# Row loads moved ahead of two parts of Wk, and the last tile's transposes moved to the start of SyncE's turn

**Trace summary.** The page is one execution under the profiler, slowest core; times in us unless marked ns, Lnnn a source line. Parts: engine busy times, 40 slices in busy tenths (PEclk is TensorE's granted clock), DMA queues, the critical chain, the costliest instruction groups (busy, mean ns, idle before and its releaser), DMA issues.

```text
span 337.0 us, 5272 instructions; the slowest of 8 cores (334.5 to 337.0 us)
## 1 busy us (share of the span) xinstructions
PE 320.1 (95%) x1599; PEld 153.0 (45%) x1630; DVE 194.6 (58%) x372; ACT 124.2 (37%) x233; POOL 78.3 (23%) x46
## 2 busy tenths in 40 slices
PE   7678999999999999999999999999999999999895
PEld 6223444444444444444455444444445444443343
DVE  1226934888610421413463488777877878778785
ACT  2223630444433011232264244344453444534670
POOL 0000500000000001000220144543445534352563
PEclk9999999999999999999999999999999999999999
DMA  6999899699742003840432345956757677577316
GB/s 172 311 343 337 155 167 242 189 206 283 166 72 116 2 0 93 211 139 0 66 95 62 64 104 149 191 131 165 128 147 201 124 190 91 157 189 123 98 63 249
DMA packets 56955, 50.47 MB, mean 150 GB/s; under 512 B 46560, under 2 KB 46816, under 8 KB 56928
## 3 DMA queue, kind: packets, MB, share of 16 engines
q1 hardware_dynamic: 54736, 45.95, 53.7%
q0 software_dynamic: 2192, 4.19, 6.6%
HBM read 31.52 MB, written 8.39 MB: 118 GB/s over the span
## 4 chain that ended last, share of the span: by engine, by line
PE 82%; DMA 9%; DVE 3%; SPq 3%; issue 2%; DVEq 0%
PE psF L411 25%; PE psF L497 17%; PE psF L513 15%; PE psBF L533 13%; PE psBF L479 8%; DMA x0i<-x 7%; PE psF L533 2%; DMA AT_sb<-A_sb 2%; DVE st L598 2%; SPq L280 1%; SPq L283 1%; PE psF L546 1%; DVE xnbuf L610 1%; DVE st L661 0%; SPq L316 0%
## 5 line engine op out<-in xcount | busy, mean ns | idle before, releaser
L513 PE MATMUL psF<-Vt,AT_sb 128*128 128x512 bf16 x263 | 60.5, 379 | 2.2 <-DMA AT_sb<-A_sb 1.8
L497 PE MATMUL psF<-xnT,QT 128*128 128x512 bf16 (+3 forms) x314 | 60.8, 346 | 0.3
L364 POOL TENSOR_TENSOR x1b<-x,bb_sb 128x1024 f32<-128x1024 f32 x15 | 35.2, 2349 | 109.0 <-DVE x L696 109.0
L411 PE MATMUL psF<-wv_sb,xnT 128*128 128x512 bf16 x252 | 55.4, 379 | 0.2
L533 PE MATMUL psBF<-wqt_sb,xqT 128*128 128x512 bf16 x205 | 47.0, 379 | 0.5 <-DVE xqT L800 0.3
L497 PEld LDWEIGHTS psF<-xnT,QT 128*128 128x128 bf16 x320 | 30.2, 98 | 30.5
L513 PEld LDWEIGHTS psF<-Vt,AT_sb 128*128 128x128 bf16 x272 | 25.9, 98 | 31.5 <-issue 2.2
L411 PEld LDWEIGHTS psF<-wv_sb,xnT 128*128 128x128 bf16 x256 | 25.1, 98 | 30.2
L661 DVE TENSOR_REDUCE st<-psF 128x1 f32<-128x1024 f32 (+7 forms) x24 | 21.5, 911 | 25.6 <-PE psF L497 19.7
L696 DVE SCALAR_TENSOR_TENSOR x<-psF,st,xr 128x512 f32<-128x512 f32 x32 | 23.4, 747 | 17.5 <-PE psF L513 16.3
L835 ACT CAST Vt<-psF 128x512 bf16<-128x512 f32 x32 | 18.5, 584 | 40.5 <-PE psF L411 40.5
(11 more groups left out here) (85 smaller groups left out, 278.0 us busy)
## 6 DMA issues: line engine op xcount, KB each, us to landing
xr<-x SPq DMA_DIRECT2D x16, 512.0 KB, 5.0
y<-outf SPq DMA_DIRECT2D x14, 512.0 KB, 3.2
xbuf<-x SPq DMA_DIRECT2D x13, 512.0 KB, 7.4
Vt<-wl SPq DMA_DIRECT2D x5, 768.0 KB, 10.7
xnT<-wl SPq DMA_DIRECT2D x3, 768.0 KB, 16.9
wv_sb<-wv POOLq DMA_DIRECT2D x8, 256.0 KB, 9.8
wqt_sb<-wqt POOLq DMA_DIRECT2D x1, 2048.0 KB, 9.5
xnT<-wr SPq DMA_DIRECT2D x3, 512.0 KB, 21.2
```

Source lines behind the costliest of these rows:

```text
L364: g.tensor_add(x1b_of(h)[:], x1[h % 2][:], bb[:]).then_inc(sem["s_x1b"], 1)
L411: ins = te.matmul(psG(g), lhsT, rhs, start=(kc == 0), stop=(kc == KC - 1))
L497: ins = te.matmul(psS[k][:, b:b + n], QT[:, kc * S + ti * 128: kc * S + (ti + 1) * 128], xnT[:, c0:c0 + n], start=(kc == 0), stop=(kc == K ...
L513: ins = te.matmul(psMM[:, sl * 512:(sl + 1) * 512], AT_sb[h % 2][:, jj, :], Vt[:, jj * D + sl * 512: jj * D + (sl + 1) * 512], start=(jj = ...
```

**Starting point.**

| | before |
|---|---|
| time, median of 3 runs (lowest to highest) | 341.31 us (339.55 to 343.35) |
| profiled execution: time, span of the slowest core | 339.01 us, 337.0 us |
| TensorE matmul busy | 320.1 us (95%) |
| VectorE, ScalarE, GpSimd busy | 194.6, 124.2, 78.3 us |
| TensorE's wait for VectorE's casts of weights (8 times) | 6.8 us |
| TensorE's wait for transposed exponentials (once) | 1.8 us |
| TensorE's wait for normalized rows (twice, L404) | 1.3 us |
| chain that ended last: TensorE, DMA, VectorE, SyncE's queue | 82%, 9%, 3%, 3% |

**Reference program.**

```
# x: (8, 2048, 1024) f32, one sequence per core
h = layernorm(x)                        # no gain, eps 1e-5
K, Q, V = h @ Wk, h @ Wq, h @ Wv        # 1024 x 1024 each
x = x + softmax(causal(Q @ K.T / 32)) @ V
h = layernorm(x)
s = max(max|h| per row, 1e-6) / 127
x = x + (clip(round(h / s)) @ weight_q.T) * s * weight_scale + bias
```

**Modification.** Of the loads in SyncE's queue, tile 0 and tile 1 go before part 2 of Wk's right half, and tile 2 before part 3. TensorE takes chunks 4 to 7 of the right half of Wm in two steps, VectorE and ScalarE get their statistics, casts and copies in an order that matches. In the last attention turn SyncE waits for the exponentials and issues their transposes as the first thing of the turn, ahead of the loads, transposes and stores that stood before them.

```diff
-            for p in range(4):
+            def load_right(p):
                 sy.dma_start(wrf[p], wr_h[p * 128:(p + 1) * 128, :]).then_inc(
                     sem[f"d_wr{p}"], 16)
+            load_right(0)
+            load_right(1)
             sy.dma_start(x0i[:], x0_h).then_inc(sem["d_x0"], 16)
-            for t in range(1, NT0):
-                load_rows(t)
+            load_rows(1)
+            load_right(2)
+            load_rows(2)
+            load_right(3)
+            load_rows(3)
...
+            def transpose_exps(i):
+                nch = ORDER[i] + 1
+                sy.wait_ge(sem["s_exp"], nhalf(i))
+                if i >= 2:
+                    sy.wait_ge(sem["s_av"], 2 * (i - 1))
+                sy.dma_start_transpose(AT_sb[i % 2][:, 0:nch, :],
+                                       A_sb[i % 2][:, 0:nch * 128]).then_inc(
+                    sem[f"d_AT{i % 2}"], 16)
             for it in range(NT + LAG + 1):
                 i, r, m, j = it, it - 1, it - LAGA - 1, it - LAG - 1
+                if i == NT - 1:
+                    transpose_exps(i)
                 if 0 <= r < NT:
                     tr = ORDER[r]
...
-                if i < NT:
-                    nch = ORDER[i] + 1
-                    sy.wait_ge(sem["s_exp"], nhalf(i))
...
+                if i < NT - 1:
+                    transpose_exps(i)
...
-            for kcs in ((0, 1), (2, 3), (4, 5, 6, 7)):
+            for kcs in ((0, 1), (2, 3), (4, 5), (6, 7)):
                 te.wait_ge(sem["s_wk"], 2 * KC + kcs[-1] // 2 + 1)
...
             copy_groups((1, 3, 5, 7))
-            for p in range(1, 4):
-                cast_right(p)
+            cast_right(1)
             stats(0)
-            for t in range(NT0):
-                if t + 1 < NT0:
-                    stats(t + 1)
-                normalize(t)
+            stats(1)
+            cast_right(2)
+            normalize(0)
+            stats(2)
+            cast_right(3)
+            normalize(1)
+            stats(3)
+            normalize(2)
+            normalize(3)
...
-            copy_groups((0, 2, 4, 6, 8, 9))
+            copy_groups((0, 2, 4, 6))
             rstd(0)
-            copy_groups((10,))
             rstd(1)
-            copy_groups((11, 12))
+            copy_groups((8, 9, 10, 11))
             rstd(2)
-            copy_groups((13,))
+            copy_groups((12, 13))
             copy_out(0)
             rstd(3)
```

**After the run.** The kernel now needs 0.83% more time.

| | before | changed |
|---|---|---|
| time, median of 22 runs each, side by side | 340.34 us | 343.20 us |
| lowest to highest | 339.06 to 343.35 us | 341.99 to 345.26 us |
| ratio, 95% interval | | 1.0083, 1.0062 to 1.0104 |
| profiled execution: time, slowest core's span | 339.01, 337.0 us | 342.72, 340.5 us |
| mean span of the 8 cores in it | 335.98 us | 339.40 us |

The changed kernel is 0.83% slower, which the interval puts clear of zero.

The account below looks back on a forecast made before the run. TensorE was taken to set the pace in both changed stretches. The front near zero and the end's losses made 1.3 us in all, giving 342.6 us, range 339.8 to 345.0.

Parts of the forecast that it names:

- The forecast of when those rows land: End: tile 14's residual rows, issued near 308.3 us, take 3.8 to 5.5 us and land between 312.1 and 313.8 us.
- the 2.74 us that were taken over from the kernel before: End: the last tile's transposes hold SyncE for 2.74 us, so tile 14's residual load goes out near 308.3 us.
- that term: End: late residual rows of tile 14 delay the last attention; 1.3 us counted in all, with the front near zero.
- the 0 to 1.6 us that were given: End: 0 to 1.6 us added before the last attention, which starts at 313 to 314.5 us, not at 312.87.
- slip a little more: End: the abs-max, rounding and transposes behind the residual come somewhat later; no separate size given.
- The front gains 1.3 and loses 1.1: nothing much: Start: earlier rows save TensorE's 1.3 us wait; late Wk parts cost about 0.7 and 0.4 us.
- 33.6 and 36.6 us were forecast: Start: Wk's part 2 lands near 33.6 instead of 30 us, part 3 near 36.6 instead of 31.6 us.
- 0.75 and 0.42 us, as forecast: Start: TensorE waits about 0.7 and 0.4 us for casts of Wk's last two quarters, wanted at about 33.7 and 36.3 us.
- That the queue can only trade one load for another: Start: earlier rows are paid for in the same DMA queue, some 1.5 us for 512 KB and 2.0 us for tile 0.

**Why the prediction was right, and where its sum was off.**

The forecast was 342.6 us, no change within 1% and slightly up: 1.3 us more than the 341.3 us that the kernel before had shown in three runs, all of it at the end, with the start near zero. Side by side the kernel took 343.2 us against 340.34 us, 2.86 us or 0.83% more. So size class and direction came true, but the sum found less than half of the increase, and that the times themselves lie 0.6 us apart is in part luck: it started from the median of three runs, which lies 1 us above that of all 22.

The main cause is the end of the kernel. SyncE issues its loads and DMA transposes in program order, and the change put the wait for the last tile's exponentials ahead of the load of the residual rows of the tile before it, tile 14. On the eight cores of the changed kernel that load went out at 306.7 to 309.1 us, where the kernel before had issued it at 295.6 to 298.1 us. On a core at full clock VectorE then waited 3.89 us for the rows, and TensorE waited 2.74 us for VectorE, because the last attention may not overwrite PSUM before the residual is out of it. The forecast described this and was right in the mechanism. Three runs show the cause. With the end of the change alone the kernel took 1.0053 times as long as before (1.0029 to 1.0078), about 1.8 us. With tile 14's rows put back in front of the transposes, TensorE no longer waited before the last attention, and no loss could be told from noise (1.0002, 0.9975 to 1.0028), though in the profile the end was still about 1 us longer. With the rows of the last tile, tile 15, issued early too, the kernel was faster than before (0.9965, 0.9941 to 0.9989).

The forecast of when those rows land was met by two errors that cancel. They were to land between 312.1 and 313.8 us, and on the eight cores they landed between 310.8 and 314.1 us (312.80 us on the slowest). But the transposes held SyncE for 1.22 to 1.24 us there and not for the 2.74 us that were taken over from the kernel before, and the start, which was to cost nothing, had made everything about 1.5 us later. With the end of the change alone the mean landing was 311.7 us.

The size of that term was a little low: 1.3 us were counted, about 1.8 us came. The wait before the last attention grew by 0.95 us as a mean of the cores, inside the 0 to 1.6 us that were given. But the forecast let the rounding behind it "slip a little more", and with the end of the change alone TensorE waited 0.73 us for it. That wait hangs on tile 14's late residual. Tile 15's rows, which also stood behind the transposes, add little in the changed kernel: VectorE waited for them on one core, 0.36 us. They set the limit once tile 14's rows are back in place: TensorE then waited 1.90 us for the rounding as a mean of the cores, and 0.33 us with tile 15's rows early too.

The step that failed is "The front gains 1.3 and loses 1.1: nothing much". With the start of the change alone, the first matmul of the queries, which ends the start, came at 46.84 us instead of 45.27 us and the median rose by 1.27 us (ratio 1.0030, 0.9996 to 1.0064). The gain was 0.2 us, not 1.3 us: TensorE's wait for normalized rows fell only from 1.18 to 0.98 us as a mean of the cores. The rows themselves did land earlier, tile 0 by 2.8 us, tile 1 by 2.4 us and tile 2 by about 1 us; the forecast took rows that land earlier for rows that are normalized earlier. It left out that ScalarE computes their reciprocal deviations in program order with its copies of Wm, and that cutting TensorE's last four chunks into two steps makes all six copies due in about the last 2 us. When the deviations alone were put ahead of those copies, the wait for normalized rows vanished and 0.47 us of waits for ScalarE's copies-out took its place; the time showed no gain that could be told from noise.

The loss at the start was 1.55 us, not 1.1 us: TensorE's waits for casts of Wk rose from 0.12 to 1.67 us. With the parts of Wk left in place and only TensorE's steps and ScalarE's order changed, there was no such wait. In this half the mechanism was right, and so were the landings: with the start of the change alone the two parts moved back landed at 33.5 and 36.8 us as means of the cores, where 33.6 and 36.6 us were forecast, and on one core of the changed kernel the waits were 0.75 and 0.42 us, as forecast. The sum was read off the slowest core, which begins the right half of Wm at 28.48 us; the mean core begins at 28.05 us and so waits longer for the same landing. The casts also start about a quarter of a microsecond after the landing, where VectorE still has row statistics to finish.

That the queue can only trade one load for another was right. In the changed kernel, loads ran at 311 to 351 GB/s between 26 and 30 us on the eight cores, with the DMA engines 0.96 to 1.04 busy. The Trainium skill, page "DMA: Bandwidth & Descriptors", section "Specifications", gives about 358 GB/s as the limit of HBM for one core; the trace agrees, though over so short a stretch the rate is rough (with the start of the change alone one core shows 372 GB/s from 22 to 26 us). There was no spare rate from which rows could come early without holding up Wk.

For the end, the same page of the Trainium skill states in its section "Queues, rings and completion order" that each DMA engine consumes the descriptors of a ring in ring order, though a later one may finish its write first. The trace agrees as far as it shows: on all eight cores tile 14's rows, issued 1.3 us after the transposes, landed 1.2 to 3.3 us after them. The larger part of the delay is the issue itself, about 10 us later than before with the end of the change alone.

Start and end add up. The two halves alone give 1.0030 and 1.0053, together 1.0083, which is the ratio of the whole; with intervals of 0.002 to 0.0034 to either side, that it fits to the last digit is chance.

**What to carry to other kernels.**

Moving an issue to the front of an in-order queue moves its wait as well: list everything that now stands behind that wait, and ask for each when it is needed. An issue that waits for late data belongs behind the loads that are ready to go, and a wait removed pays only if the next chain, here residual, rounding and transposes, is let go with it. When rows are loaded earlier, follow them through every engine that touches them before counting the consumer's wait as won, and price what was pushed back in the same queue.

**What the runs showed that was not expected.**

TensorE's clock fell on some cores after a wait, and not on others after a longer one. Windows of the changed kernel, the first two lines from core 1 and the last three from core 4 (stretch, length, busy time of TensorE's matmuls, its weight loads, VectorE, ScalarE and GpSimd, granted clock, DMA share, GB/s):

```profile
26.00:30.00 4.00, 2.71 (x13) 1.30 (x14) 3.08 (x6) 2.67 (x5) 0.00 (x0) 1.00 1.04 351
...
314.00:316.00 2.00, 0.64 (x3) 0.32 (x4) 1.54 (x2) 0.00 (x0) 0.00 (x0) 1.00 1.13 386
...
26.00:30.00 4.00, 3.57 (x11) 1.43 (x12) 3.54 (x8) 2.40 (x5) 0.00 (x0) 0.67 0.97 324
...
314.00:316.00 2.00, 1.93 (x5) 0.72 (x6) 1.90 (x5) 0.00 (x0) 0.09 (x1) 0.52 0.98 328
316.00:318.00 2.00, 2.00 (x7) 0.76 (x6) 1.62 (x5) 1.61 (x2) 2.00 (x1) 0.63 0.03 10
```

Core 4 waited 2.11 us before its last attention and was then granted 0.52 of full speed, close to the lower of the two levels (1.2 of 2.4 GHz); its 16 matmuls took 5.28 us. Core 1 waited 2.74 us at the same place, held 1.00, and took 3.67 us. At 26 to 30 us three cores of that execution were granted 0.57 to 0.67. The loss at the start is as large in an execution in which no core had a low clock, so the clock is not its cause, but on a single core a drop can cost nearly as much as the wait in front of it (1.61 us after 2.11 us on core 4, by the 3.67 us of core 1). Why one core drops and another does not was not tried.

An issue of DMA transposes held SyncE for very different times: 1.22 us for the early one on core 1, 2.74 us for the same tile on the slowest core of the kernel before, and 3.17 us on core 1 for the transposes of quantized rows behind the residual load, where the last such issue in the kernel before took 1.22 to 1.23 us on all eight cores. What sets this was not tried.
